# A graph kernel on one core: small norm work, x + b2 and xd moved between VectorE, ScalarE and GpSimd, in a new order of slots

## The chip, the cores and the metric

The kernel runs on one core of a Trainium2 chip. The metric is the device time of one execution in microseconds (us); lower is better. Five engines with their own instruction streams meet at semaphores: TensorE (PE), VectorE (DVE), ScalarE (ACT), GpSimd (POOL) and SyncE (SP), which here issues all DMAs.

## What is computed

For each of 32 graphs g, x[g] and adj[g] are 256 x 256 (fp32). With H = (adj != 0):

```python
# layer 0: hypergraph convolution, relu, layer norm, hypergraph convolution, residual
w = adj[0, :]                                  # first row
Dn = 1 / (H @ w) (0 where H @ w <= 0);  Be = 1 / H.sum(axis=0)
S  = H @ diag(Be) @ H.T
v  = relu(Dn[:, None] * (S @ x @ W1.T) + b1)   # 256 x 512
h  = layer_norm(v) * gamma + beta
y  = Dn[:, None] * (S @ h @ W2.T) + b2 + x
x1 = layernorm(x + y)
# layer 1: A = max(H, I), d = 1/sqrt(A.sum(-1))
x2 = layernorm(x1 + tanh(diag(d) A diag(d) @ x1 @ W + b))
```

## The kernel before

Each fp32 operand of a product is split into a high and a low part (names ending in hi and lo); a product is the sum of the products of parts, so each result in PSUM is copied out by ScalarE (hi) and then subtracted by another engine (lo). The 256 rows are two tiles of 128 partitions, so most steps work on 128x512 elements.

A graph passes through these steps; the names are those of the tiles in the rows:

- adj_t -> Hb (0/1 mask in bf16, VectorE L537) -> HTb (DMA transpose, L240) -> HT (ScalarE L389, which also sums the counts cnt) -> Be, split in Behi and Belo -> HBhi (ScalarE L409), HBlo (GpSimd L277) -> product s -> Shi (L367), Slo (L596).
- x_t -> xhi, xlo (L313); product u = x.T S -> uhi (L415), ulo (L555); products r0, r1 with W1 -> z (L603, L591) -> v = relu(z) -> transposes v0, v1 on TensorE -> vhi, vlo (L507, L515) -> product w with G (W2 with gamma, centred) -> hw (L570, times the reciprocal deviation rs_v) -> hwhi (L363), hwlo (L309) -> product y (with S) -> tile y (L486: times Dn, plus xb = 2 x + b2, L530).
- Norm of y (bn_stats, bn_aggr, then ve_y, rs_y by the power -0.5, nb_y on GpSimd) -> x1 (L429) -> xdhi (L358), xdlo (L583), that is x1 times d -> product z with HT, after HT's diagonal has been raised to 1 (L577, called the HT maximum below) -> zhi (L379), zlo (L479) -> product a with W -> a_pre (L562) -> th (L371) -> res = x1 + th (L317) -> norm -> out_t (L422) -> store.

Every engine runs a hand-written list of steps called a slot, once for each t from -4 to 35. A step of slot t works on graph t + n with its own offset n, so one slot holds one step of each kind for some eight different graphs. The list's order is the order of issue: an engine never passes a step that waits. The middle slots are a loop of four slots per turn. A step looks like this:

```python
if live(t, -1):
    g, j, j2 = t - 1, (k + 3) % 4, (k + 1) % 2
    dve.wait_ge(a_xd, g + 1)
    for c in range(CT):
        last = nc.vector.scalar_tensor_tensor(xdlo[:, j2, c], x1[:, j, c], sc[:, j, 2 + c:3 + c],
                                              xdhi[:, j2, c].bitcast(F32), ALU.mult, ALU.subtract)
    last.then_inc(v_xd, 1)
```

Waits name a semaphore and a count (here: ScalarE has written xdhi of graph g). Buffers of a graph alternate over 2 or 4 copies.

Of the kernel before, what the change touches and what calls it, by code (L numbers as in the profile page):

```python
# [11 lines left out]
EPS = 1e-5  # L12
TINY = 1.2e-38
AHEAD, BEHIND = 4, 4
PEELED = 6
# [3 lines left out]
def bass_resnorm_graph_layers(nc, x, adj, W1, b1, gamma, beta, W2, b2, W, b, out):  # L19
# [8 lines left out]
    FIRST, LAST = -AHEAD, NG - 1 + BEHIND  # L28
# [5 lines left out]
    def once(t, at, step):  # L34

        if isinstance(t, int) and t == at:
            step()
# [21 lines left out]
    with ctx:  # L59
# [3 lines left out]
        def sem(name):  # L63
# [5 lines left out]
        tiny = sb("tiny", [P, CT])  # L69
        eps = sb("eps", [P, CT])  # L70
        minus = sb("minus", [P, CT])
        half_pow = sb("half_pow", [P, 4])
        Wn = sb("Wn", [P, DT, D])
        ones_sq = sb("ones_sq", [P, P])
        g_mean = sb("g_mean", [P, DT])
        g_sum = sb("g_sum", [P, DT])
        b_sum = sb("b_sum", [P, DT])
        W1hi, W1lo = sb("W1hi", [P, DT, DH], F32R), sb("W1lo", [P, DT, DH], F32R)
# [3 lines left out]
        b2_b = sb("b2_b", [P, CT, D])  # L82
        bL_b = sb("bL_b", [P, D])
# [10 lines left out]
        cnt1 = sb("cnt1", [P, 2, CT])  # L94
        Be = sb("Be", [P, 2, CT])
# [6 lines left out]
        sc_mask = sb("sc_mask", [P, 2, CT])  # L102
        sc = sb("sc", [P, 4, 4])
        Dn = sb("Dn", [P, 4, CT])
        uhi, ulo = sb("uhi", [P, 2, DT, C], F32R), sb("ulo", [P, 2, DT, C], F32R)
        z = sb("z", [P, 2, CT, DH])
        v = sb("v", [P, 2, CT, DH])
        W1n = z[:, 0].rearrange("p t (u d) -> p (t u) d", d=D)
        W2n = z[:, 1]
# [8 lines left out]
        ve_y, nm_y, nb_y = (sb(f"{n}_y", [P, 2, CT]) for n in ("ve", "nm", "nb"))  # L118
        x1 = sb("x1", [P, 4, CT, D])
        xdhi, xdlo = sb("xdhi", [P, 2, CT, D], F32R), sb("xdlo", [P, 2, CT, D], F32R)  # L120
        zhi, zlo = sb("zhi", [P, 2, DT, C], F32R), sb("zlo", [P, 2, DT, C], F32R)
        a_pre = sb("a_pre", [P, 2, CT, D])
        th = sb("th", [P, 2, CT, D])
        res = sb("res", [P, 2, CT, D])
        bn_o, ag_o, rs_o = sb("bn_o", [P, 2, CT, 6]), sb("ag_o", [P, 2, CT, 2]), sb("rs_o", [P, 2, CT])
        ve_o, nm_o, nb_o = (sb(f"{n}_o", [P, 2, CT]) for n in ("ve", "nm", "nb"))
# [3 lines left out]
        Gn, Bn = (buf[:].rearrange("p b t d -> p b (t d)") for buf in (th, out_t))  # L130
# [653 lines left out]
```

## Time and profile before

| what | value |
|---|---|
| median of 3 runs | 455.36 us (454.8 to 457.23) |
| the profiled execution, its own time | 455.31 us |
| its span (first to last instruction) | 453.5 us |
| mean granted TensorE clock | 0.976 of full speed |
| busy: PE, DVE, ACT, POOL | 416.4, 406.7, 329.8, 375.1 us |
| instructions | 9634 |

The span leaves out 1.8 us of the profiled execution's own time. An engine is busy while an instruction of its is between start and end; an instruction that has started and waits for a port counts as busy. Columns of the rows below: in a timeline a row is start in us, length in us, engine, line, operation, what it writes and reads, shapes and how many were merged.

### The profile page before, as it was taken

The numbers are of one execution on the slowest core, as the hardware profiler recorded it, in microseconds if no ns is written. First come the engines' busy times: TensorE is split into PE (matmuls) and PEld (weight loads), VectorE is DVE, ScalarE is ACT, GpSimd is POOL, SyncE is SP. The second block draws the span as 40 slices with busy tenths as digits, with TensorE's granted clock in tenths as the row PEclk, the third lists the DMA queues.
The fourth block names the chain that finished last, engine by engine and source line by source line (L and its number), as shares of the span: only waits on it lengthen the run. The fifth ranks groups of instructions, "written<-read, shape, count | busy, mean of one in ns | idle before, by whom it ended". The sixth has DMA issues, their size and how long they took to land.

```text
span 453.5 us, 9634 instructions
## 1 busy us (share of the span) xinstructions
PE 416.4 (92%) x3092; PEld 396.7 (87%) x3092; DVE 406.7 (90%) x1072; ACT 329.8 (73%) x709; POOL 375.1 (83%) x719
## 2 busy tenths in 40 slices
PE   0589999999999999999999999999999999999741
PEld 0568999999999999999999999999999999999731
DVE  0588899999999999999999999999999999999751
ACT  2465666788778887778778788778877887776642
POOL 2536888998999999998999999998999999896543
PEclk9989999999999999999999999999999999999975
DMA  5842222232223233322222333322222332100002
GB/s 160 211 92 62 59 58 59 51 90 59 61 73 81 81 81 81 81 61 56 74 54 81 81 81 81 81 71 52 70 63 69 83 83 58 38 25 24 25 23 69
DMA packets 63896, 32.23 MB, mean 71 GB/s; under 512 B 37504, under 2 KB 63232, under 8 KB 63872
## 3 DMA queue, kind: packets, MB, share of 16 engines
q1 hardware_dynamic: 63872, 31.93, 27.9%
q8 instruction: 12, 0.20, 0.2%
q14 instruction: 12, 0.10, 0.1%
HBM read 19.33 MB, written 8.39 MB: 61 GB/s over the span
## 4 chain that ended last, share of the span: by engine, by line
PE 89%; DVE 3%; SPq 2%; POOL 2%; DMA 2%; ACT 1%; issue 1%; ACTq 0%; POOLq 0%
PE ps L626 82%; PE ps L704 3%; PE ps L711 3%; DMA HTb<-Hb 1%; SPq L240 1%; DMA adj_t<-in_adj_dram 1%; DVE y L486 1%; DVE bn_y L501 0%; DVE vlo L515 0%; POOL rs_o L324 0%; POOL hwlo L309 0%; POOL res L317 0%; ACT x L429 0%; PE ps L651 0%; SPq L199 0%
## 5 line engine op out<-in xcount | busy, mean ns | idle before, releaser
L309 POOL TENSOR_TENSOR hwlo<-hw,hwhi 128x512 fp32r<-128x512 f32 x32 | 47.7, 1492 | 15.4 <-ACT hwhi L363 15.4
L317 POOL TENSOR_TENSOR res<-x,th 128x512 f32<-128x512 f32 x32 | 41.6, 1301 | 8.4 <-ACT th L371 8.4
L429 ACT ACTIVATE x<-y,nb_y,rs_y 128x256 f32<-128x256 f32 x64 | 35.0, 594 | 15.3 <-POOL nb_y L287 15.2
L313 POOL TENSOR_TENSOR xlo<-x_t,xhi 128x512 fp32r<-128x512 f32 x32 | 42.5, 1329 | 0.0
L626 PE MATMUL ps<-Ghi,vhi 128*128 128x256 f32 x256 | 40.7, 281 | 1.7 <-DVE vlo L515 1.7
L626 PE MATMUL ps<-HBhi,HT 128*128 128x258 f32 x128 | 26.6, 290 | 16.5 <-POOL HBlo L277 12.6
L626 PE MATMUL ps<-Glo,vhi 128*128 128x256 f32 x256 | 40.8, 282 | 0.0
L626 PE MATMUL ps<-Ghi,vlo 128*128 128x256 f32 x256 | 40.8, 282 | 0.0
L626 PE MATMUL ps<-W1hi,uhi 128*128 128x512 f32 x128 | 40.4, 397 | 0.0
L626 PE MATMUL ps<-W1lo,uhi 128*128 128x512 f32 x128 | 40.3, 397 | 0.0
L626 PE MATMUL ps<-W1hi,ulo 128*128 128x512 f32 x128 | 40.2, 396 | 0.0
L422 ACT ACTIVATE out_t<-res,nb_o,rs_o 128x256 f32<-128x256 f32 x64 | 35.0, 597 | 4.6 <-POOL nb_o L326 4.5
L379 ACT CAST zhi<-ps 128x512 fp32r<-128x512 f32 x32 | 18.8, 587 | 25.1 <-PE ps L626 24.8
L626 PEld LDWEIGHTS ps<-Ghi,vhi 128*128 128x128 f32 x256 | 34.7, 189 | 2.3 <-DVE vlo L515 1.5
L583 DVE SCALAR_TENSOR_TENSOR xdlo<-x,sc,xdhi 128x256 fp32r<-128x256 f32 x64 | 34.4, 577 | 2.0 <-ACT xdhi L358 2.0
L375 ACT ACTIVATE v<-z 128x512 f32<-128x512 f32 x32 | 20.2, 633 | 20.9 <-DVE z L591 20.9
L277 POOL TENSOR_TENSOR HBlo<-HT,Belo 128x512 fp32r<-128x512 f32 x32 | 33.3, 1041 | 2.5
L626 PEld LDWEIGHTS ps<-HBhi,HT 128*128 128x128 f32 x128 | 20.3, 194 | 16.7 <-issue 12.6
L626 PEld LDWEIGHTS ps<-Glo,vhi 128*128 128x128 f32 x256 | 34.9, 188 | 0.0
L626 PEld LDWEIGHTS ps<-Ghi,vlo 128*128 128x128 f32 x256 | 34.8, 188 | 0.0
L409 ACT ACTIVATE HBhi<-HT,Behi 128x256 fp32r<-128x256 f32 x64 | 29.2, 504 | 6.7 <-POOL Behi L334 6.7
L415 ACT CAST uhi<-ps 128x512 fp32r<-128x512 f32 x32 | 18.8, 587 | 19.1 <-PE ps L626 19.1
(118 smaller groups left out, 1562.6 us busy)
## 6 DMA issues: line engine op xcount, KB each, us to landing
adj_t<-in_adj_dram SPq DMA_DIRECT2D x32, 256.0 KB, 2.9
x_t<-in_x_dram SPq DMA_DIRECT2D x32, 256.0 KB, 2.9
out_dram<-out_t SPq DMA_DIRECT2D x32, 256.0 KB, 2.2
wd_t<-in_adj_dram SPq DMA_DIRECT2D x64, 1.0 KB, 2.0
HTb<-Hb SPq DMA_TRANSPOSE x64, 2.7
z<-in_L_gnn_W_dram SPq DMA_DIRECT2D x2, 512.0 KB, 4.5
b_b<-in_L_gnn_b_dram SPq DMA_DIRECT2D x2, 256.0 KB, 6.0
x<-in_L_gnn_gamma_dram SPq DMA_DIRECT2D x1, 256.0 KB, 5.6
```

What stands on the lines that cost most here:

```text
L277: nc.gpsimd.tensor_tensor(HBlo[:, j2, :, 0:C], HT[:, j].bitcast(F32), Belo[:, j2].unsqueeze(2).to_broadcast([P, CT, C]), ALU.mult).then_in ...
L309: nc.gpsimd.tensor_tensor(hwlo[:, j2], hw[:, j2], hwhi[:, j2].bitcast(F32), ALU.subtract).then_inc(g_w, 1)
L313: nc.gpsimd.tensor_tensor(xlo[:, j2], x_t[:, j], xhi[:, j2].bitcast(F32), ALU.subtract).then_inc(g_x, 1)
L317: nc.gpsimd.tensor_tensor(res[:, j2], x1[:, j], th[:, j2], ALU.add).then_inc(g_res, 1)
L375: nc.scalar.activation(v[:, j2, 1], z[:, j2, 1], ACT.Relu).then_inc(a_relu1, 1)
L379: nc.scalar.copy(zhi[:, j2].rearrange("p t c -> p (t c)"), ps[:, Z_BANK]).then_inc(a_z, 1)
L409: last = nc.scalar.activation(HBhi[:, j2, e, 0:C], HT[:, j, e].bitcast(F32), ACT.Copy, scale=Behi[:, j2, e:e + 1].bitcast(F32))
L415: nc.scalar.copy(uhi[:, j2].rearrange("p t c -> p (t c)"), ps[:, U_BANK]).then_inc(a_u, 1)
L422: last = nc.scalar.activation(out_t[:, j2, c], res[:, j2, c], ACT.Identity, bias=nb_o[:, j2, c:c + 1], scale=rs_o[:, j2, c:c + 1])
L429: last = nc.scalar.activation(x1[:, j, c], y[:, j2, c], ACT.Identity, bias=nb_y[:, j2, c:c + 1], scale=rs_y[:, j2, c:c + 1])
L583: last = nc.vector.scalar_tensor_tensor(xdlo[:, j2, c], x1[:, j, c], sc[:, j, 2 + c:3 + c], xdhi[:, j2, c].bitcast(F32), ALU.mult, ALU.sub ...
L626: last = nc.tensor.matmul(out_ap, left(q), right(q), start=(n == 0), stop=(n == total - 1))
```

## The change

- xb becomes x + b2/2 and moves from VectorE to GpSimd (one 128x512 add); y is then half of its old value, and its norm uses EPS/4. W2 and beta are halved beforehand to fit. b2 is halved once.
- xdlo moves from VectorE to GpSimd (128x512). For it VectorE writes a new tile xd = (y - mean) * (rs_y * d), two tensor_scalar of 128x256 with per-partition scalars, and ScalarE's xdhi becomes one copy of xd (128x512). x1 no longer comes before xd.
- Tiny (128x2) steps leave GpSimd for VectorE: the + EPS of the three norms, nb_y and nb_o, Behi and Belo; the powers -1 of Be and Dn become VectorE's reciprocal. GpSimd keeps the four powers -0.5 (now 128x2 each) and gets rsd = rs_y * d.
- TensorE transposes z in place of v, and relu comes after the transpose: vhi is a relu, vlo is scalar_tensor_tensor (max, subtract) where it was tensor_tensor. ScalarE still makes v for the statistics.
- Every engine's slot has a new order and new offsets, t runs from -6 to 37, seven slots are peeled ahead of the loop where it was six. W2, gamma and beta are loaded before the first adj.
- All products of TensorE stay in number and shape.

The core of the diff (VectorE and GpSimd):

```diff
-AHEAD, BEHIND = 4, 4
-PEELED = 6
+FIRST = -6
+AHEAD, BEHIND = 6, 6
+PEELED = 7
...
-                    nc.vector.scalar_tensor_tensor(xb[:, j2], x_t[:, j], 2.0, b2_b[:], ALU.mult, ALU.add).then_inc(v_xb, 1)
+                    nc.gpsimd.tensor_tensor(xb[:, j2], x_t[:, j], b2h_b[:], ALU.add).then_inc(g_xb, 1)
...
-                        last = nc.vector.scalar_tensor_tensor(xdlo[:, j2, c], x1[:, j, c], sc[:, j, 2 + c:3 + c],
-                                                              xdhi[:, j2, c].bitcast(F32), ALU.mult, ALU.subtract)
+                    pool.wait_ge(a_xd, g + 1)
+                    nc.gpsimd.tensor_tensor(xdlo[:, j2], xd[:, j2], xdhi[:, j2].bitcast(F32), ALU.subtract).then_inc(g_xd, 1)
+                    dve.wait_ge(g_rsd, g + 1)
+                    for c in range(CT):
+                        last = nc.vector.tensor_scalar(xd[:, j2, c], y[:, j2, c], ag_y[:, j2, c, 0:1], rsd[:, j2, c:c + 1],
+                                                       ALU.subtract, ALU.mult)
+                    last.then_inc(v_xd, 1)
...
-                    nc.gpsimd.tensor_tensor(ve_y[:, j2], ag_y[:, j2, :, 1], eps[:], ALU.add).then_inc(g_ey, 1)
+                    nc.vector.tensor_scalar(ve_y[:, j2], ag_y[:, j2, :, 1], EPS / 4, None, ALU.add).then_inc(v_epy, 1)
+                    nc.gpsimd.tensor_tensor(rsd[:, j2], rs_y[:, j2], dinv[:, j], ALU.mult).then_inc(g_rsd, 1)
```

VectorE before, in the later part of a slot (hw, the HT maximum, xdlo, the two halves of z and Slo between them):

```order
L570 SCALAR_TENSOR_TENSOR hw<-ps,rs_v,bW_b 128x256 [waits v_rstd,hw_in_psum]
L570 SCALAR_TENSOR_TENSOR hw<-ps,rs_v,bW_b 128x256
L577 TENSOR_TENSOR HT<-HT,ident 128x2x128 [waits s_in_psum]
L583 SCALAR_TENSOR_TENSOR xdlo<-x,sc,xdhi 128x256 [waits xd_hi]
L583 SCALAR_TENSOR_TENSOR xdlo<-x,sc,xdhi 128x256
L591 SCALAR_TENSOR_TENSOR z<-ps,Dn,b_b 128x512 [waits dn_ready,r_in_psum1]
L596 TENSOR_TENSOR Slo<-ps,Shi 128x512 [waits s_hi]
L603 SCALAR_TENSOR_TENSOR z<-ps,Dn,b_b 128x512 [waits o_bn,r_in_psum0]
```

Neither norm steps of 128x2 nor xd stand here before. VectorE after, in the later part of a slot (Behi and Belo are the split reciprocal count, ve_y the variance of y plus EPS/4, nb_y the shift for x1):

```order
L562 TENSOR_SCALAR Behi<-icnt 128x2 [waits cnt_inverse]
L566 TENSOR_SCALAR ve_y<-ag_y 128x2 [waits y_stats]
L570 SCALAR_TENSOR_TENSOR Belo<-icnt,Behi 128x2 [waits be_hi]
L579 SCALAR_TENSOR_TENSOR nb_y<-ag_y,rs_y 128x2
L593 SCALAR_TENSOR_TENSOR hw<-ps,rs_v,bW_b 128x256 [waits hw_in_psum,v_rstd]
L593 SCALAR_TENSOR_TENSOR hw<-ps,rs_v,bW_b 128x256
L604 TENSOR_TENSOR zlo<-ps,zhi 128x512 [waits z_hi]
L609 TENSOR_SCALAR Hb<-adj_t 128x512 [waits adj_in0]
L616 SCALAR_TENSOR_TENSOR z<-ps,Dn,b_b 128x512 [waits dn_ready,r_in_psum0]
L622 TENSOR_SCALAR xd<-y,ag_y,rsd 128x256 [waits y_rstd_dinv]
L622 TENSOR_SCALAR xd<-y,ag_y,rsd 128x256
L426 SCALAR_TENSOR_TENSOR z<-ps,Dn,b_b 128x512 [waits r_in_psum1]
```

The small steps have come in, xdlo has gone, and xd stands between the two halves of z, waiting for rsd of the same slot, which in turn is made from this slot's ve_y. The HT maximum stands five rows ahead of this piece, right before the aggregation of y.

GpSimd before, in the later part of a slot, from the row ahead of hwlo to res:

```order
L305 TENSOR_TENSOR Dn<-sc,sc_mask 128x2 [waits scalars_powered]
L309 TENSOR_TENSOR hwlo<-hw,hwhi 128x512 [waits hw_hi]
L313 TENSOR_TENSOR xlo<-x_t,xhi 128x512 [waits x_hi]
L317 TENSOR_TENSOR res<-x,th 128x512 [waits tanh_done]
```

GpSimd after, from res of one slot to xdlo of the next (the first HBlo and HBhi are two columns of w, the second HBlo is the 128x512 one):

```order
L288 TENSOR_TENSOR res<-x,a_pre 128x512 [waits tanh_done]
L292 TENSOR_TENSOR rs_y<-ve_y,half_pow 128x2 [waits y_var_eps]
L298 TENSOR_TENSOR HBlo<-wd_t,HBhi 128x2 [waits w_hi]
L303 TENSOR_TENSOR rsd<-rs_y,dinv 128x2 [waits y_rstd]
L307 TENSOR_TENSOR HBlo<-HT,Belo 128x2x256 [waits be_lo]
L315 TENSOR_TENSOR hwlo<-hw,hwhi 128x512 [waits hw_hi]
L319 TENSOR_TENSOR rs_o<-ve_o,half_pow 128x2 [waits o_var_eps]
L264 TENSOR_TENSOR HBhi<-wd_t,ones_sq 128x2 [waits wd_in1]
L268 TENSOR_TENSOR xdlo<-xd,xdhi 128x512 [waits xd_hi]
```

The four long steps res, HBlo, hwlo and xdlo stand around the small rs_y, rsd and rs_o; xb and xlo follow behind xdlo.

## Rows read from the trace of the kernel before

**Rows 1.** The page's first part: busy time, share of the span, instructions.
```profile
PE 416.4 (92%) x3092; PEld 396.7 (87%) x3092; DVE 406.7 (90%) x1072; ACT 329.8 (73%) x709; POOL 375.1 (83%) x719
```

**Rows 2.** Busy time by stretch: PE, PEld, DVE, ACT, POOL; clock, DMA, GB/s.
```profile
60.00:400.00 340.00, 340.00 (x2572) 325.97 (x2571) 332.22 (x880) 270.99 (x587) 312.64 (x584) 1.00 0.28 70
```

**Rows 3.** Chain that ended last: start us, us, what.
```profile
17.62 0.92 ACT HT L389 x4
...
21.75 4.01 PE ps L626 x14
...
33.26 8.27 PE ps L626 x56
...
44.53 9.19 PE ps L626 x64
...
423.82 3.12 PE ps L626 x24
```

**Rows 4.** Timeline of VectorE, one slot of the middle.
```profile
207.19 0.14 DVE L494 TENSOR_SCALAR sc_mask<-ps 128x2 f32<-128x2 f32 x1
207.26 0.14 DVE L495 SCALAR_TENSOR_TENSOR sc_in<-wd_t,ps 128x2 f32<-128x2 f32 x1
...
208.58 0.68 DVE L515 TENSOR_TENSOR vlo<-ps,vhi 128x512 fp32r<-128x512 f32 x1
...
209.91 0.67 DVE L530 SCALAR_TENSOR_TENSOR xb<-x_t,b_b 128x512 f32<-128x512 f32 x1
210.50 0.41 DVE L537 TENSOR_SCALAR Hb<-adj_t 128x512 bf16<-128x512 f32 x1
...
214.12 0.87 DVE L583 SCALAR_TENSOR_TENSOR xdlo<-x,sc,xdhi 128x256 fp32r<-128x256 f32 x2
215.01 0.75 DVE L591 SCALAR_TENSOR_TENSOR z<-ps,Dn,b_b 128x512 f32<-128x512 f32 x1
```

**Rows 5.** Timelines of VectorE and GpSimd at 61.6 and 158 us.
```profile
61.63 1.92 DVE L583 SCALAR_TENSOR_TENSOR xdlo<-x,sc,xdhi 128x256 fp32r<-128x256 f32 x2
...
61.92 1.34 POOL L309 TENSOR_TENSOR hwlo<-hw,hwhi 128x512 fp32r<-128x512 f32 x1 [0.89 <-ACT hwhi L363]
...
158.14 1.04 POOL L277 TENSOR_TENSOR HBlo<-HT,Belo 128x512 fp32r<-128x512 f32 x1
...
158.83 0.90 DVE L530 SCALAR_TENSOR_TENSOR xb<-x_t,b_b 128x512 f32<-128x512 f32 x1
...
159.14 0.64 POOL L282 TENSOR_TENSOR ve_y<-ag_y,eps 128x2 f32<-128x2 f32 x1
```

**Rows 6.** VectorE's lines in numbers: duration ns min/median/max, first and last start.
```profile
L583 DVE SCALAR_TENSOR_TENSOR xdlo<-x,sc,xdhi x64: 467/475/1602, 49.3 to 437.4; 128x256 fp32r<-128x256 f32 x64
...
L464 DVE TENSOR_SCALAR res<-ones_sq,b_sum x2: 283/794/1304, 23.2 to 23.4; 128x128 f32<-128x128 f32 x2
```

**Rows 7.** Timeline around 22 to 25 us, VectorE and GpSimd.
```profile
22.43 0.88 DVE L461 TENSOR_SCALAR th<-th,g_mean 128x512 f32<-128x512 f32 x2
...
23.32 1.32 POOL L313 TENSOR_TENSOR xlo<-x_t,xhi 128x512 fp32r<-128x512 f32 x1
```

**Rows 8.** Timelines of TensorE, ScalarE and GpSimd, one slot of the middle.
```profile
208.17 0.40 PE L626 MATMUL ps<-Shi,xhi 128*128 128x256 f32 x2
...
209.61 0.62 PE L626 MATMUL ps<-Ghi,vhi 128*128 128x256 f32 x4
...
209.81 0.59 ACT L415 CAST uhi<-ps 128x512 fp32r<-128x512 f32 x1 [0.83 <-PE ps L626]
210.29 1.09 ACT L422 ACTIVATE out_t<-res,nb_o,rs_o 128x256 f32<-128x256 f32 x2
...
214.90 0.64 ACT L371 ACTIVATE th<-a_pre 128x512 f32<-128x512 f32 x1
...
211.63 0.70 POOL L293 TENSOR_TENSOR rs_v<-ve_v,half_pow 128x2 f32<-128x2 f32 x1
...
217.38 1.30 POOL L317 TENSOR_TENSOR res<-x,th 128x512 f32<-128x512 f32 x1
```

More of the change, by code:

```diff
@@ L605, in slot @@
                 if live(t, -3):
                     g, j2 = t - 3, (k + 1) % 2
-                    if not live(t, 1):
+                    if not live(t, 2):
                         dve.wait_ge(v_bno, g + 1)
@@ new lines, in slot @@
+                if at(t, -2):
+                    dve.wait_ge(w1_hi, 1)
+                    nc.vector.tensor_tensor(W1lo[:], ps[:, T1_BANK[0]:T1_BANK[0] + 2, 0:DH], W1hi[:].bitcast(F32),
+                                            ALU.subtract).then_inc(w1_lo, 1)
+                if live(t, 1):
+                    g, j2 = t + 1, (k + 1) % 2
+                    if not live(t, 0):
+                        dve.wait_ge(v_bv1, g + 1)
+                    for c in range(CT):
+                        last = nc.vector.bn_aggr(ag_v[:, j2, c], bn_v[:, j2, c])
+                    last.then_inc(v_agv, 1)
@@ new lines, in slot @@
+                if live(t, 0):
+                    g, j2 = t, k % 2
+                    if not live(t, 1):
+                        dve.wait_ge(v_bny, g + 1)
+                    for c in range(CT):
+                        last = nc.vector.bn_aggr(ag_y[:, j2, c], bn_y[:, j2, c])
+                    last.then_inc(v_agy, 1)
+                if live(t, -3):
+                    g, j2 = t - 3, (k + 1) % 2
+                    dve.wait_ge(v_ago, g + 1)
+                    nc.vector.tensor_scalar(ve_o[:, j2], ag_o[:, j2, :, 1], EPS, None, ALU.add).then_inc(v_epo, 1)
@@ new lines, in slot @@
+                if at(t, -3):
+                    dve.wait_ge(s_id, 7)
+                    for o in range(DT):
+                        last = nc.vector.tensor_scalar(b_sq[:, o], ones_sq[:], b_sum[:, o:o + 1], None, ALU.mult)
+                    last.then_inc(b_c, 1)
+                if live(t, -1):
+                    g, j2 = t - 1, (k + 1) % 2
+                    nc.vector.scalar_tensor_tensor(nb_y[:, j2], ag_y[:, j2, :, 0], -1.0, rs_y[:, j2], ALU.mult,
+                                                   ALU.mult).then_inc(v_nby, 1)
@@ L697, in slot @@
                     last.then_inc(p_y, 1)
-                once(t, -1, wait_constants)
+                if live(t, -1):
+                    g, j, j2 = t - 1, (k + 3) % 4, (k + 1) % 2
+                    pe.wait_ge(g_xd, g + 1)
+                    for d in range(DT):
+                        cs = slice(d * P, (d + 1) * P)
+                        last = product(ps[:, Z_BANK, d * C:(d + 1) * C],
+                                       [(lambda q: xdhi[:, j2, q, cs], lambda q: HT[:, j, q]),
+                                        (lambda q: xdlo[:, j2, q, cs], lambda q: HT[:, j, q])], CT)
+                    last.then_inc(p_z, 1)
@@ new lines, in slot @@
+                if live(t, 2):
+                    g, j, j2 = t + 2, (k + 2) % 4, k % 2
+                    pe.wait_ge(v_s, g + 1)
+                    for d in range(DT):
+                        cs = slice(d * P, (d + 1) * P)
+                        last = product(ps[:, U_BANK, d * C:(d + 1) * C],
+                                       three(lambda q: xhi[:, j2, q, cs], lambda q: xlo[:, j2, q, cs],
+                                             lambda q: Shi[:, j, q], lambda q: Slo[:, j, q]), CT)
+                    last.then_inc(p_u, 1)
@@ new lines, in slot @@
+                if live(t, 1):
+                    g, j2 = t + 1, (k + 1) % 2
+                    pe.wait_ge(v_v0, g + 1)
+                    for c in range(CT):
+                        cs = slice(c * P, (c + 1) * P)
+                        last = product(ps[:, W_BANK, c * D:(c + 1) * D],
+                                       three(lambda q: vhi[:, j2, q, cs], lambda q: vlo[:, j2, q, cs],
+                                             lambda q: Ghi[:, q], lambda q: Glo[:, q]), HT_)
+                    last.then_inc(p_w, 1)
```

865 lines of the change are left out of this document (407 added, 458 removed).

## Prediction, made before the changed kernel ran

> **What bounds the kernel now.** I read the busy shares first [rows 1]: TensorE and VectorE are both near 90%, so the stretches decide. Between 60 and 400 us TensorE is busy for 340.00 of 340.00 us at full clock; VectorE for 332.22, GpSimd for 312.64 [rows 2]. So the middle is TensorE's, and no other engine's saving can shorten it. The chain of waits gives the pace [rows 3]: product w of graph 0 starts at 33.26, of graph 1 at 44.53, of graph 31 at 423.82; that is (423.82 - 44.53)/30 = 12.64 us per slot. VectorE's busy time per slot is 332.22/340 x 12.64 = 12.35, so it has 0.29 us to spare. What can be won lies at the edges: 44.5 us ahead of w of graph 1, and 29.7 behind w of graph 31. The question for the middle is whether anything now takes more than 12.64 per slot.
>
> **VectorE's own work.** Start to start, xb takes 0.59 (209.91 to 210.50), the xdlo pair 0.89 (214.12 to 215.01), a small step 0.07 (207.19 to 207.26) [rows 4]. Removed: 0.59 + 0.89 + 0.07 (sc_mask) = 1.55. Added: ten small steps x 0.07 = 0.70. Five of the new order's steps wait for a result written one or two rows earlier on VectorE itself (y behind bn_v, ve_v, the HT maximum behind bn_y, Behi, Belo); a small one lasts 0.14 but lets the next begin after 0.07, so each such wait loses about 0.09: 0.46. Two vlo become the other form: 0.75 for z against 0.68 for vlo [rows 4], 2 x 0.07 = 0.14. xd is two tensor_scalar of 128x256 with per-partition scalars: 128x512 takes 0.48 (0.88 for two that overlap [rows 7]) and 128x128 takes 0.283 [rows 6], so 0.35 each and 0.60 for both with an overlap of 0.08. Sum: 12.35 - 1.55 + 0.70 + 0.46 + 0.14 + 0.60 = 12.70. Busy time counts the tail of an instruction behind which the engine waited, so the work itself is rather 12.2; I take 12.2 to 12.7. By itself that about fits 12.64.
>
> **Waits for GpSimd.** This is the dearest part. Rows show that some VectorE and GpSimd instructions exclude each other. The xdlo pair from 61.63 took 1.92 where 0.87 is usual: hwlo of GpSimd began at 61.92 between its two instructions, and the second waited until it ended [rows 4, 5]; up to 1602 ns stand for one xdlo of 475 [rows 6]. xb from 158.83 took 0.90 instead of 0.67 since HBlo (158.14 to 159.18) was running, and GpSimd's next, ve_y, then took 0.64 for want of xb's end [rows 5]. A tensor_scalar with a per-partition scalar is in it too: two of 128x128, begun 23.2 and 23.4, took 283 and 1304 ns, with xlo (23.32, 1.32) come in between [rows 6, 7]. From xb: whoever is first keeps the other out until 0.1 to 0.15 before its own end, and whoever asked first is next. I use 0.13.
>
> The Trainium skill ("SBUF — State Buffer", section "Who interferes with whom") says it of VectorE instructions with two SBUF inputs, and of tensor_scalar that uses both ports: the second to issue is fully blocked until the first finishes. The trace agrees, but for the 0.13; counted to the full end, the three waits below would be 0.39 longer and the slot 14.4.
>
> Before, GpSimd's long steps stand where VectorE rarely needs the port. Now look at xd. It waits for rsd; on GpSimd the 128x512 HBlo stands directly behind rsd and hwlo behind that, so by the time xd may start HBlo has begun. If VectorE asks during HBlo, its first xd gets in at HBlo's end, hwlo asked meanwhile, and the second waits another 1.2. If VectorE is later, it meets hwlo. Either way 0.4 to 1.6 us, which VectorE has not got, so VectorE falls behind and the slot becomes longer than TensorE's.
>
> **The new period.** With VectorE behind, I follow the loop that then closes, from the end of the second xd:
> - xdhi on ScalarE 0.04 + 0.62 (between out_t's and th's forms, th 0.64 [rows 8]); xdlo on GpSimd 0.07 + 1.30 as xlo (1.32 [rows 7]): 2.03.
> - TensorE: u is 12 narrow matmuls in 1.44 (208.17 to 209.61 [rows 8]), z 8 of them, 0.96 + 0.04, then u 1.44: 4.47.
> - ScalarE: uhi starts 0.20 behind (209.81), out_t 0.48 later, takes 1.15; HT 0.86 (0.92 to its end [rows 3]); th 0.64: 7.80. GpSimd's res starts 0.07 later, keeps the port 1.30 - 0.13: 9.04 [rows 8].
> - VectorE in that time does z, bn_o, bn_v, nb_o, Slo, a_pre, vlo, the statistics, y, ulo, bn_y: 8.2 (an estimate: its 12.2 less 4.0 from the maximum to xd), and comes to the HT maximum 0.4 after res has started; waits 0.8 until 9.04. From there the maximum 0.34, aggregation 0.15 and five small steps with a wait, 0.32, to ve_y: 9.85.
> - ve_y 0.19, rs_y and two small steps 0.97 (0.70 for the power [rows 8]), HBlo 1.04 - 0.13 with Hb waiting for it 0.45 and then holding GpSimd for 0.27 (0.41 [rows 4] less 0.14): 12.19. hwlo 1.29 (1.34 less 0.05 of waiting [rows 5]) - 0.13: 13.35. xd, which has waited 0.4: 0.67 to the end of its second: **14.0**.
>
> The waits in it (0.8, 0.45, 0.4, nb_o 0.06) put on VectorE's 12.2 also give 13.9. TensorE then waits 1.3 per slot. In 24 slots (graph offsets all live) the period is 14.0; in the first three and the last three, without xdlo, res or Hb, I take 12.6, or 75.8 for six. From w of graph 1 to w of graph 31: 24 x 14.0 + 75.8 = 411.8, against 379.3: **+32.5**.
>
> **The edges.** W2, gamma and beta (1 MB) now come before adj, so the first s starts some 2 us later than now. But the second one needn't hold up TensorE: today HT of graph 1, begun at 17.62 when its transpose had landed behind the weights' loads, leads to s at 21.75 [rows 3], and r, z and the G transposes follow it. In the new order u and r of graph 0 and then s go first, the G work is long done, and w of graph 0 starts at some 29 where it was 33.26; w of graph 1 at 39.5 instead of 44.53: **-5**, an estimate by placing the first rows, between -2 and -6.5. At the end, from w of graph 31 on, x1 (two, in series) leaves the chain and rsd, xd, xdhi, xdlo stand for nb_y, x1, xdhi, xdlo: **-0.3**. SP's loads: adj and x are asked for a slot earlier against their use than now, and x's buffer is freed by GpSimd's xb in place of VectorE's; a load has a whole slot for it, so I cost this at nothing. If that cover went, Hb would be late and the masks of the next graph with it.
>
> The sum: 455.31 + 32.5 - 5 - 0.3 = **482.5**. The profiled execution's 455.31 is the median of 455.36 within 0.05, so it needs no correction.
>
> **The rivals.**
> - *Shorter loop.* The HT maximum is 0.4 late for res by sums of eight us each. If it comes first and small steps get by, only Hb's, xd's and nb_o's waits stay: 12.2 + 0.9 = 13.1 to 13.3 per slot: 24 x 13.2 + 75.8 - 379.3 = +13, less 5.3: 463. For it: the narrow margin. Against: the small steps right behind the maximum (ve_o, Behi, Belo, nb_y) then meet res themselves. No row has such a small step against a long GpSimd one, so each may cost 0 or up to 1.17.
> - *TensorE keeps the pace.* If xd's or GpSimd's steps fall so that no wait is over the spare time, the period stays 12.64 and only the edges count: 455.3 - 5.3 = 450, faster. For it: VectorE's port-taking work falls from 0.59 + 0.89 + 0.67 to 0.60 + 0.67 plus small ones; three long waits of xdlo today cost nothing. Against: xd can't start before HBlo has. It decides if VectorE's waits per slot stay under about 0.4.
> - *Worse:* HBlo splits the xd pair from time to time (another 1.2), period 14.5: 494.
>
> **How the numbers follow.** The loop of 14.0 gets 0.45, the shorter loop 0.27, TensorE's pace 0.20, worse 0.08. The range reaches from the edge of TensorE's case, 449 with the larger gain at the edges, to 490 (14.3 per slot). The loop's own range is 470 to 490. About 0.5% is what a measurement of this kernel can tell from no change. Faster by over that is TensorE's case, nearly whole, and a little of the shorter loop: 0.2; within it 0.05; slower 0.75.
>
> **What would show it.** In the middle: TensorE idle 0.5 to 1.4 us per slot, mostly at z or u; VectorE's busy share at 97% or more with xd's longest over 1 us and the HT maximum near 1.2 us instead of 0.42; GpSimd's xdlo released by ScalarE's xdhi. At the start w of graph 0 near 29 us. I am wrong if xd's median is 0.35 and TensorE is still at 100% in the middle; then the port waits were mis-placed. If the pace is over 12.64 but the HT maximum takes 0.42, the loop is another one.

## The result, and the profile after the change

The changed kernel takes 493.72 us (median of 4 runs, 493.62 to 494.7) against 455.74 (4 runs, 454.8 to 457.23): 1.083 times as long, 95% interval 1.080 to 1.086. The forecast was 482.5 with a range up to 490; slower was right, the size was 11 us short. The profiled execution took 494.7, the longest of the four; its span is 492.9.

The page's busy line, and below it the stretch that answers to [rows 2]:

```profile
PE 427.5 (87%) x3092; PEld 391.5 (79%) x3092; DVE 457.3 (93%) x1327; ACT 313.4 (64%) x677; POOL 348.5 (71%) x430
```

```profile
60.00:400.00 340.00, 314.16 (x2307) 288.26 (x2305) 334.44 (x976) 228.34 (x498) 256.68 (x310) 1.00 0.24 63
```

TensorE had 340.00 of 340.00 and now has 314.16; VectorE has 334.44. The same TensorE work is spread over a longer span, and it is VectorE that sets the pace: it is busy for 98% of this stretch. Where product w starts (a timeline of TensorE; Ghi x vhi is its first matmul), for graphs 1, 4, 28 and 31:

```profile
42.17 0.63 PE L635 MATMUL ps<-Ghi,vhi 128*128 128x256 f32 x4
...
81.99 0.63 PE L635 MATMUL ps<-Ghi,vhi 128*128 128x256 f32 x4
...
422.84 0.63 PE L635 MATMUL ps<-Ghi,vhi 128*128 128x256 f32 x4
...
462.62 0.74 PE L635 MATMUL ps<-Ghi,vhi 128*128 128x256 f32 x4
```

From w of graph 1 to w of graph 31 it is 420.45 us, where [rows 3] have 379.29. The 24 slots between graphs 4 and 28 take (422.84 - 81.99)/24 = 14.20 each, and the first three and last three 39.82 and 39.78, that is 13.3 each. (In the kernel before, the slots between the same graphs take (387.28 - 82.64)/24 = 12.69 each.) One slot of the middle, VectorE (start, length, engine, line, operation, out<-in):

```profile
146.35 1.04 DVE L622 TENSOR_SCALAR xd<-y,ag_y,rsd 128x256 f32<-128x256 f32 x2
...
149.23 0.20 DVE L441 SCALAR_TENSOR_TENSOR nb_o<-ag_o,rs_o 128x2 f32<-128x2 f32 x1
...
155.59 0.42 DVE L534 TENSOR_TENSOR HT<-HT,ident 128x256 fp32r<-128x256 f32 x1
...
156.09 1.22 DVE L546 TENSOR_SCALAR ve_o<-ag_o 128x2 f32<-128x2 f32 x1
157.23 0.15 DVE L550 RECIPROCAL icnt<-cnt 128x2 f32<-128x2 f32 x1
...
159.15 0.87 DVE L609 TENSOR_SCALAR Hb<-adj_t 128x512 bf16<-128x512 f32 x1
```

and GpSimd beside it:

```profile
145.45 1.47 POOL L315 TENSOR_TENSOR hwlo<-hw,hwhi 128x512 fp32r<-128x512 f32 x1
...
155.99 1.29 POOL L288 TENSOR_TENSOR res<-x,a_pre 128x512 f32<-128x512 f32 x1 [0.97 <-ACT a_pre L353]
...
158.69 1.04 POOL L307 TENSOR_TENSOR HBlo<-HT,Belo 128x512 fp32r<-128x512 f32 x1
```

Read them side by side. ve_o is two numbers per partition and lasts 1.22 us: it is issued 0.10 behind res and ends 0.03 behind it. Hb lasts 0.87 where [rows 4] have 0.41: HBlo is running. The xd pair lasts 1.04 while hwlo runs. None of this is idle time in the profile: a blocked instruction counts as busy, so VectorE reads 93% and 14.20 us of slot hold some 12.4 us of work. In the slot shown ve_o is the one that meets res. In the 24 slots it is ve_o in 18, Behi in 5 and the HT maximum in one, which is why the mean of ve_o below is under its 1.22. The same in numbers, VectorE's groups between 82 and 423 us (busy us, mean ns of one | idle before):

```profile
L622 DVE TENSOR_SCALAR xd<-y,ag_y,rsd 128x256 f32<-128x256 f32 x48 | 25.1, 561 | 0.0
L546 DVE TENSOR_SCALAR ve_o<-ag_o 128x2 f32<-128x2 f32 x24 | 23.0, 958 | 0.0
L609 DVE TENSOR_SCALAR Hb<-adj_t 128x512 bf16<-128x512 f32 x24 | 20.9, 870 | 0.0
...
L562 DVE TENSOR_SCALAR Behi<-icnt 128x2 fp32r<-128x2 f32 x24 | 8.6, 359 | 0.0
```

Against what they take unblocked in the runs below (ve_o 135, Behi 170, Hb 410, nb_o 145 ns, the xd pair 0.74 us), the waits per slot are ve_o 0.82, Behi 0.19, Hb 0.46, xd 0.30, nb_o 0.05: 1.82. 14.20 less 1.82 is 12.4 us of own work, in which 0.2 us of idling for its own results is counted. What TensorE waits for in that stretch (us in all, times, longest):

```profile
PE ps L635 <- DVE zlo L604: 15.8, 24, 0.8
PE ps L745 <- DVE z L426: 10.9, 24, 0.5
```

### The profile page after: what moved, and what is told of

Read it like the earlier page. It is cut to its first block, busy times and chain, and to the rows that moved or that the text cites. A ratio compares the mean times of both kernels' runs of the same rounds, so it can differ in the third digit from the quotient of the medians.

```text
span 492.9 us, 9405 instructions
## 1 busy us (share of the span) xinstructions
PE 427.5 (87%) x3092; PEld 391.5 (79%) x3092; DVE 457.3 (93%) x1327; ACT 313.4 (64%) x677; POOL 348.5 (71%) x430
## 4 chain that ended last, share of the span: by engine, by line
DVE 81%; PE 6%; issue 5%; DMA 2%; ACT 2%; SPq 1%; POOL 1%; DVEq 0%; POOLq 0%; ACTq 0%
DVE xd L622 7%; DVE y L495 6%; DVE ve_o L546 5%; DVE a_pre L452 5%; PE ps L635 5%; DVE bn_y L526 4%; DVE z L616 4%; DVE Hb L609 4%; DVE bn_v L486 4%; DVE z L426 4%; DVE ulo L516 4%; DVE bn_o L432 4%; DVE bn_v L437 3%; DVE vlo L458 3%; DVE zlo L604 3%
## 5 line engine op out<-in xcount | busy, mean ns | idle before, releaser
L363 ACT CAST hwhi<-hw 128x512 fp32r<-128x512 f32 x32 | 19.8, 618 | 73.5 <-DVE hw L593 73.5
L288 POOL TENSOR_TENSOR res<-x,a_pre 128x512 f32<-128x512 f32 x32 | 41.8, 1305 | 31.8 <-ACT a_pre L353 31.7
L284 POOL TENSOR_TENSOR rs_v<-ve_v,half_pow 128x2 f32<-128x2 f32 x32 | 22.4, 701 | 54.4 <-DVE ve_v L512 54.4
L268 POOL TENSOR_TENSOR xdlo<-xd,xdhi 128x512 fp32r<-128x512 f32 x32 | 41.0, 1282 | 12.8 <-ACT xdhi L381 12.8
L635 PE MATMUL ps<-Whi,zhi 128*128 128x256 f32 x128 | 29.1, 310 | 23.5 <-DVE zlo L604 23.5
L635 PEld LDWEIGHTS ps<-Whi,zhi 128*128 128x128 f32 x128 | 19.7, 192 | 36.4 <-DVE zlo L604 36.3
L315 POOL TENSOR_TENSOR hwlo<-hw,hwhi 128x512 fp32r<-128x512 f32 x32 | 46.1, 1441 | 2.2 <-ACT hwhi L363 2.2
L332 ACT CAST uhi<-ps 128x512 fp32r<-128x512 f32 x32 | 18.8, 588 | 37.0 <-PE ps L635 37.0
L276 POOL TENSOR_TENSOR xb<-x_t,b_b 128x512 f32<-128x512 f32 x32 | 41.5, 1298 | 0.0
L622 DVE TENSOR_SCALAR xd<-y,ag_y,rsd 128x256 f32<-128x256 f32 x64 | 37.2, 620 | 0.4 <-POOL rsd L303 0.4
```

The costliest lines, as they stand in the source:

```text
L268: nc.gpsimd.tensor_tensor(xdlo[:, j2], xd[:, j2], xdhi[:, j2].bitcast(F32), ALU.subtract).then_inc(g_xd, 1)
L276: nc.gpsimd.tensor_tensor(xb[:, j2], x_t[:, j], b2h_b[:], ALU.add).then_inc(g_xb, 1)
L288: nc.gpsimd.tensor_tensor(res[:, j2], x1[:, j], th[:, j2], ALU.add).then_inc(g_res, 1)
L315: nc.gpsimd.tensor_tensor(hwlo[:, j2], hw[:, j2], hwhi[:, j2].bitcast(F32), ALU.subtract).then_inc(g_w, 1)
L622: last = nc.vector.tensor_scalar(xd[:, j2, c], y[:, j2, c], ag_y[:, j2, c, 0:1], rsd[:, j2, c:c + 1], ALU.subtract, ALU.mult)
L635: last = nc.tensor.matmul(out_ap, left(q), right(q), start=(n == 0), stop=(n == total - 1))
```

## The experiments

Theory 1 is the forecast's: VectorE stands still because one of its instructions and a long one of GpSimd exclude each other. Rival 2: VectorE's own work, with its new small steps, fills the slot. Rival 3: the loop through u, uhi, out_t, HT, th and res is the limit by its lengths. An edit is made to the changed kernel unless something else is said. "Period" is the mean distance of two starts of product w between graphs 4 and 28, as in the 14.20 above; the 14.26 of the expectations is the length of most of these slots. Where no range stands beside a time, the kernel ran once.

### GpSimd's long steps cut short

```diff
-nc.gpsimd.tensor_tensor(res[:, j2], x1[:, j], th[:, j2], ALU.add).then_inc(g_res, 1)
+nc.gpsimd.tensor_tensor(res[:, j2, 0, 0:2], x1[:, j, 0, 0:2], th[:, j2, 0, 0:2], ALU.add).then_inc(g_res, 1)
```

and the same for xdlo, xb, xlo, hwlo and HBlo.

> GpSimd's six long steps (xdlo, xb, xlo, res, HBlo, hwlo) work on 2 columns in place of 512; the rest of those tiles keeps a constant, so the low parts, the residual sum and x + b2 are left out. Every step, wait and order stays. Theory 1 (VectorE stands still because a long GpSimd step holds the port; per slot 1.08 for ve_o behind res, 0.46 for Hb behind HBlo, 0.32 for xd behind hwlo, 0.05 for nb_o): the waits go, the period falls from 14.26 to TensorE's 12.65, ve_o, Hb and xd take 0.13, 0.41 and 0.70. Rival 2 (VectorE's own work with its ten new small steps and waits for its own results fills the slot): Hb and xd get short but the period stays at 13.5 or more with VectorE over 97% busy. Rival 3 (the loop through u, uhi, out_t, HT, th, res is the limit by its lengths, not by the port): res is 1.1 shorter in it, so the period falls by about that, to 13.1 to 13.2, and TensorE still waits for zlo and z.

Measured: 445.74 us, period 12.60. TensorE is busy all of the middle again:

```profile
100.00:380.00 280.00, 280.00 (x2138) 268.45 (x2137) 273.30 (x912) 214.55 (x467) 98.19 (x287) 1.00 0.27 73
```

VectorE does all it does in the changed kernel, at a period 1.6 us shorter; per slot it is busy 12.30 and idle 0.30. Rival 2 falls. Then res alone:

> Only GpSimd's res works on 2 columns in place of 512 (the residual sum is left out, the norm works on a constant). Theory 1: only ve_o's wait of 1.08 goes; Hb's and xd's stay about as they are: period 13.1 to 13.3, some 27 us less in all. Rival 2: less than 0.3 per slot. Rival 3: like theory 1 here, 13.1 to 13.3.

Measured: 461.33 us, period 13.16 (the timeline has 0.15 for ve_o, 0.86 for Hb and 1.05 for the xd pair). One port wait of 1.0 removed, 1.0 less per slot. That doesn't part theory 1 from rival 3, since res is shorter here and no longer in the way. Nor does the next run, by its own expectation; the one with split small steps does.

### res moved, its work kept

ScalarE's th goes ahead of uhi, GpSimd's res ahead of rs_v; res gets four buffers.

```diff
-        res = sb("res", [P, 2, CT, D])
+        res = sb("res", [P, 4, CT, D])
...
+                if live(t, -2):
+                    g, j, j2 = t - 2, (k + 2) % 4, k % 2
+                    pool.wait_ge(a_th, g + 1)
+                    nc.gpsimd.tensor_tensor(res[:, j], x1[:, j], th[:, j2], ALU.add).then_inc(g_res, 1)
                 if live(t, 1):
                     g, j2 = t + 1, (k + 1) % 2
                     pool.wait_ge(v_epv, g + 1)
```

> Of the reordering only the part about res: th ahead of uhi on ScalarE, res ahead of rs_v on GpSimd, four buffers of res; Hb and xd stay. Theory 1: the small steps from ve_o to Behi take 0.13 to 0.17, Hb's 0.46 and xd's 0.32 stay, period about 13.2, as with res cut to two columns. Rival 2: period stays over 14. Rival 3 says 13.2 too, since res is no more behind out_t and HT.

Measured: 463.97 us, period 13.16. As expected to 0.04, with res at full length and the small steps short (busy us, mean ns of one | idle before; VectorE between 100 and 400 us, GpSimd over the whole span):

```profile
L564 DVE TENSOR_SCALAR Behi<-icnt 128x2 fp32r<-128x2 f32 x23 | 3.9, 170 | 0.0
L548 DVE TENSOR_SCALAR ve_o<-ag_o 128x2 f32<-128x2 f32 x23 | 3.1, 136 | 0.0
```

```profile
L284 POOL TENSOR_TENSOR res<-x,a_pre 128x512 f32<-128x512 f32 x32 | 41.4, 1294 | 7.6 <-ACT a_pre L334 7.6
```

Two moved steps win back 29.8 us of the 38.0.

### Small steps of one column

```diff
-nc.vector.tensor_scalar(ve_o[:, j2], ag_o[:, j2, :, 1], EPS, None, ALU.add).then_inc(v_epo, 1)
+for c in range(CT):
+    last = nc.vector.tensor_scalar(ve_o[:, j2, c:c + 1], ag_o[:, j2, c, 1:2], EPS, None, ALU.add)
+last.then_inc(v_epo, 1)
```

> The small steps ve_o, Behi, ve_y and Belo of 128x2 are each two of 128x1; nothing else is changed, and there are four more instructions in VectorE's slot. In the bench a tensor_scalar of 128x1 took 0.15 while GpSimd's 128x512 ran, the 128x2 one 1.00. Theory 1: ve_o and Behi take 0.15 each and no longer stand behind res; Belo (two SBUF inputs, one column, not measured) passes or waits for the rest of res, some 0.7. Period 13.3 to 13.5 if all pass (14.26 - 1.08 + 4 x 0.07), 14.0 if Belo waits. Rival 2: 14.5, four instructions more. Rival 3: 14.2 to 14.3.

Measured: 484.3 us, period 13.81, between my two cases. The timeline of VectorE, and below it GpSimd's res:

```profile
154.72 0.18 DVE L547 TENSOR_SCALAR ve_o<-ag_o 128x1 f32<-128x1 f32 x2
154.82 0.16 DVE L552 RECIPROCAL icnt<-cnt 128x2 f32<-128x2 f32 x1
154.89 0.14 DVE L559 SCALAR_TENSOR_TENSOR Dn<-ps,idn 128x2 f32<-128x2 f32 x1
155.01 0.22 DVE L565 TENSOR_SCALAR Behi<-icnt 128x1 fp32r<-128x1 f32 x2
155.15 0.21 DVE L571 TENSOR_SCALAR ve_y<-ag_y 128x1 f32<-128x1 f32 x2
155.26 0.62 DVE L577 SCALAR_TENSOR_TENSOR Belo<-icnt,Behi 128x1 f32<-128x1 f32 x2
```

```profile
154.31 1.49 POOL L288 TENSOR_TENSOR res<-x,a_pre 128x512 f32<-128x512 f32 x1 [0.66 <-ACT a_pre L353]
```

Nothing in the loop of rival 3 is touched, and res even lasts longer, yet the slot is 0.4 shorter: rival 3 falls. ve_o, Behi and ve_y pass beside res, and Belo, with two SBUF inputs, stands at one column too, for the rest of res, some 0.5.

### One step moved at a time

Hb alone, from behind zlo to behind bn_y:

> Only Hb of VectorE moved, from behind zlo to behind bn_y, where GpSimd waits for th. Theory 1: Hb takes 0.41 instead of 0.87, the period falls by 0.46 to 13.8, less what the later HT maximum loses more behind res. Rivals 2 and 3: no change, since neither the sum of the work nor the loop through res is touched.

Measured: 493.95 us, period 14.17. Hb takes 0.42 as forecast, and nothing is won. The xd pair pays:

```profile
159.59 1.66 DVE L624 TENSOR_SCALAR xd<-y,ag_y,rsd 128x256 f32<-128x256 f32 x2
```

```profile
158.47 1.04 POOL L307 TENSOR_TENSOR HBlo<-HT,Belo 128x512 fp32r<-128x512 f32 x1
159.47 1.30 POOL L315 TENSOR_TENSOR hwlo<-hw,hwhi 128x512 fp32r<-128x512 f32 x1
```

In the changed kernel xd comes 0.90 behind hwlo's start (146.35 and 145.45) and waits for the rest of it. With Hb gone from ahead of it, it comes 0.12 behind (159.59 and 159.47) and waits for nearly all of it. My 13.8 had left that out. xd alone:

> Only xd of VectorE moved, from behind z to behind hw, and GpSimd's rs_o from behind hwlo to between rsd and HBlo, so that xd meets a power instead of HBlo or hwlo. Theory 1: the xd pair takes 0.7 instead of 1.04; zlo, Hb and z come 0.65 later, so Hb meets hwlo instead of HBlo, or gets by. If it gets by 13.6, if it waits for the rest of hwlo 14.2 or more: a moved step is worth what it leaves, not what it was freed from. Rivals 2 and 3: 14.26 as before.

Measured: 511.04 us, period 14.44, the slowest of all. The xd pair takes 0.74, Hb 0.67, and nb_o, 0.20 before, takes 0.72: it now meets xdlo. VectorE is also idle for 0.14 more per slot, most of it for rsd ahead of xd. The upper of my two cases was 14.2 "or more". In the start two slots take 17.3 and 17.0, where rs_o, which is to shield xd, doesn't exist yet for the first graphs (that this is the cause wasn't tried by itself). In both kernels ve_o still stands behind res. With it there, a step freed from one long neighbour lands on the next.

### All placed together, three times

> All work is done; only the order differs from the changed kernel. ScalarE's th comes ahead of uhi, GpSimd's res ahead of rs_v (with four buffers of res), Hb of VectorE behind bn_y, xd behind hw, and GpSimd's rs_o between rsd and HBlo. So each of the three port waits should find GpSimd idle or in a power. Theory 1: ve_o, Hb and xd take 0.13, 0.41 and 0.7; period 12.65 to 12.9, the whole 445 to 460. Rival 2: period over 13.5, the whole over 475. Rival 3: res is out of the loop, period 12.65 to 13.2.

Measured: 485.4 us (482.8 to 485.72, 4 runs), ratio to before 1.062 (1.057 to 1.068), period 13.54. ve_o, Hb and xd take 0.14, 0.43 and 0.74 as forecast; the forecast period doesn't hold. It lies in rival 2's band, but with VectorE busy for 12.98 of 13.54, so its work doesn't fill the slot here either. And this order is 21 us slower than moving res alone: three waits gone, others come in. nb_o takes 0.72 behind xdlo; TensorE waits for zlo (13.4 us between 100 and 380); and Wlo, GpSimd's step done once in slot 1, puts three long steps in a row there:

```profile
61.42 2.38 DVE L608 TENSOR_SCALAR xd<-y,ag_y,rsd 128x256 f32<-128x256 f32 x2 [1.38 <-POOL rsd L303]
```

```profile
59.79 1.30 POOL L294 TENSOR_TENSOR Wlo<-Wn,Whi 128x512 fp32r<-128x512 f32 x1
...
61.34 1.04 POOL L313 TENSOR_TENSOR HBlo<-HT,Belo 128x512 fp32r<-128x512 f32 x1
62.34 1.31 POOL L321 TENSOR_TENSOR hwlo<-hw,hwhi 128x512 fp32r<-128x512 f32 x1
```

xd waits 1.38 for rsd behind Wlo, then its first half for HBlo and its second for hwlo; that slot takes 18.8 us. The second order:

> All work is done. Beyond the reordering before: zhi ahead of uhi on ScalarE and zlo behind bn_y on VectorE, so that TensorE doesn't wait for zlo; nb_o behind Slo, into the stretch in which GpSimd computes the power dinv (it took 0.72 behind xdlo); Hb behind the HT maximum; y no longer waits for bn_v; Wlo of GpSimd, done once, behind rs_v and not ahead of HBlo, where xd took 2.38. Theory 1: VectorE's slot is its own work, 12.4, TensorE sets 12.6 again, and the whole is 440 to 452, at or below the kernel before. Rival 2: period 13 or more.

Measured: 463.13 us (462.62 to 463.5, 4 runs), ratio 1.017 (1.013 to 1.020), period 12.94. In the middle no VectorE instruction stands for more than 0.06 behind GpSimd. It missed by 0.3 per slot: TensorE's s waits for HBlo, which stands behind rs_o, in about half of the slots, and VectorE for Shi (0.33) and uhi (0.22) behind it.

```profile
156.23 0.48 PE L640 MATMUL ps<-HBhi,HT 128*128 128x258 f32 x2 [0.15 <-POOL HBlo L314]
```

The third puts HBlo into GpSimd's wait for ve_y:

> All work is done. Beyond the second reordering: HT and HBhi ahead of out_t on ScalarE; icnt, Dn, Behi and Belo ahead of bn_y on VectorE; HBlo on GpSimd right behind rs_v, into its wait of 1.8 for ve_y; ve_y ahead of the HT maximum and Hb. So s no longer waits for HBlo (0.15 to 0.3 per slot), and in the first slots, where rs_o does not exist yet, xd meets nothing (2.40 instead of 0.73 in three slots). Theory 1: TensorE busy all of the middle, period 12.6 to 12.7, the first slots 3 to 4 us shorter, 447 to 454 in all, below the kernel before.

Measured: 455.7 us (453.31 to 456.69, 10 runs), ratio 0.9995 (0.997 to 1.002), period 12.71:

```profile
100.00:380.00 280.00, 280.00 (x2115) 266.65 (x2115) 274.78 (x906) 209.09 (x462) 236.63 (x287) 1.00 0.26 72
```

All 38 us are back with the same division of the work; only the order within the slots differs. TensorE sets the pace as in [rows 2], and at the pace of the kernel before (12.69 between the same graphs). One port wait is left, ve_o's with a mean of 459 ns, and costs nothing since VectorE has room. My band was 447 to 454: the period is 12.71 and not 12.6, product w of graph 0 starts at 33.66 (31.77 in the changed kernel), and the slot with Wlo still takes 14.02. Its start mended:

```diff
-                if at(t, -3):
+                if at(t, -5):
                     sp.dma_start(W1n[:], W1.rearrange("(t p) d -> p t d", p=P)).then_inc(s_w1, 16)
...
-                if at(t, 1):
+                if at(t, 0):
                     pool.wait_ge(ww_hi, 1)
                     nc.gpsimd.tensor_tensor(Wlo[:], Wn[:], Whi[:].bitcast(F32), ALU.subtract).then_inc(ww_lo, 1)
```

> All work is done. The third reordering with its start mended: W1's load behind the first x load, two slots earlier (its transposes waited 2.07 for it), and Whi and Wlo, done once, a slot earlier (the slot with Wlo took 14.02 in place of 12.6). The period of 12.70 is TensorE's and stays. Expected: product w of graph 0 at 31.5 instead of 33.66, that slot 1.3 shorter, the whole 3 to 3.5 less than the third reordering: 451.5 to 452.5, 0.7% faster than the kernel before. If the start is bound by something else than W1's load, 454 to 455.

Measured: 456.53 us (453.86 to 458.04, 12 runs), ratio 0.9999 (0.998 to 1.002). Wrong. W1's load was what the start waited for: w of graph 0 starts 2.90 earlier, at 30.76, w of graph 1 at 41.15. But the next slot takes 16.55 instead of 12.3, since Wlo, now in slot 0, stands ahead of HBlo:

```profile
44.56 1.30 POOL L291 TENSOR_TENSOR Wlo<-Wn,Whi 128x512 fp32r<-128x512 f32 x1
45.81 0.46 POOL L295 TENSOR_TENSOR HBlo<-wd_t,HBhi 128x2 fp32r<-128x2 f32 x1
46.22 1.22 POOL L300 TENSOR_TENSOR HBlo<-HT,Belo 128x512 fp32r<-128x512 f32 x1
...
48.33 1.27 POOL L322 TENSOR_TENSOR hwlo<-hw,hwhi 128x512 fp32r<-128x512 f32 x1
```

rsd is late by that, and xd meets hwlo (1.66 from 48.41). No version that does all the work beats the kernel before. Why TensorE's own period is 12.71 here (12.69 in the kernel before) and 12.60 with GpSimd's short steps, busy all the time in all three, is open.

### The disputed cost by itself

```python
ins = nc.vector.tensor_copy(small[:, 0:1], ps[:, 0:1])       # tells GpSimd to start its step
nc.vector.tensor_copy(delay[:], ps[:, 0:256])                # 0.42 us, PSUM source
vector_ops()[i][1]()                                         # the instruction under test
```

> No graph work at all: x is copied to the output, and beside it VectorE issues one instruction each time about 0.4 us into a GpSimd tensor_tensor of 128x512 (length 1.2), into a GpSimd power of 128x2 (0.7), and with GpSimd idle; 14 kinds of VectorE instruction, three times each. Theory 1: tensor_scalar with source and result in SBUF waits until GpSimd's 128x512 step ends however small it is (128x2 takes 0.8 to 1.0 instead of 0.13), reciprocal perhaps too, and scalar_tensor_tensor and tensor_tensor with two SBUF inputs; those with PSUM as a source don't. None waits for the power. Rival: small steps go through, and ve_o's 1.22 in the changed kernel is another wait (for its own result or for a semaphore); then all 128x2 kinds take 0.13 to 0.2 here.

One line each: duration ns min/median/max of nine, three of them beside GpSimd's 128x512, three beside the power, three alone:

```profile
L34 DVE TENSOR_SCALAR small<-p x9: 169/169/1071, 3.2 to 122.8; 128x2 f32<-128x2 f32 x9
...
L35 DVE TENSOR_SCALAR small<-p x9: 153/154/155, 8.1 to 124.9; 128x1 f32<-128x1 f32 x9
...
L36 DVE RECIPROCAL small<-p x9: 166/166/167, 12.7 to 127.1; 128x2 f32<-128x2 f32 x9
...
L37 DVE SCALAR_TENSOR_TENSOR small<-p,q x9: 160/161/994, 17.3 to 129.3; 128x2 f32<-128x2 f32 x9
...
L39 DVE TENSOR_SCALAR small<-ps x9: 159/160/161, 27.0 to 133.6; 128x2 f32<-128x2 f32 x9
...
L42 DVE BATCH_NORM_STATS2 bn<-p x9: 427/427/429, 40.8 to 143.8; 128x6 f32<-128x256 f32 x9
...
L43 DVE TENSOR_SCALAR r<-p x9: 426/427/1258, 45.4 to 146.8; 128x512 f32<-128x512 f32 x9
```

A maximum far over the median is a block, a flat triple is none. Theory 1 holds, and the rival falls: two columns wait like 512 (0.83 us each, 1000 less 169 and 1258 less 427, when issued 0.29 us into GpSimd's step). Reciprocal, which it had as "perhaps", doesn't wait. The second bench varies GpSimd's side:

> No graph work: x is copied to the output. The same bench with other kinds: VectorE's tensor_scalar of 128x2, 128x3 and 128x2 with stride, scalar_tensor_tensor and tensor_tensor of 128x1, the two-scalar tensor_scalar of 128x256 that makes xd, a copy of 128x512, and a tensor_scalar that writes to PSUM, each into GpSimd's tensor_tensor, tensor_scalar, copy and memset of 128x512 and a power of 128x64. Theory 1: two SBUF inputs are blocked even at one column (Belo of 128x1 took up to 0.7 in the kernel with split steps), everything else is free only if it has one column or a PSUM side; all GpSimd kinds with 512 elements block, a power doesn't at any width. Rival: the block depends on GpSimd's instruction having two inputs, so its tensor_scalar, copy and memset block nobody.

VectorE's duration in ns (median of three), issued 0.28 to 0.31 us into GpSimd's instruction; in brackets that one's own length. The column of the power shows what each takes unblocked. tensor_scalar of 128x3 and of a strided 128x2 took what 128x2 takes, tensor_tensor of 128x1 what scalar_tensor_tensor takes:

| VectorE | tensor_tensor (1261) | tensor_scalar (1488) | copy (613) | memset (524) | power 128x64 |
|---|---|---|---|---|---|
| tensor_scalar 128x2 | 1000 | 350 | 332 | 240 | 169 |
| scalar_tensor_tensor 128x1 | 990 | 340 | 320 | 160 | 160 |
| two-scalar tensor_scalar 128x256 | 1122 | 472 | 455 | 413 | 413 |
| copy 128x512 | 1258 | 606 | 589 | 497 | 427 |
| tensor_scalar to PSUM, 128x512 | 695 | 695 | 695 | 695 | 695 |

Neither side of the expectation holds whole. One-input GpSimd steps do block, against the rival; but its tensor_scalar of 1.49 us blocks for about 0.2 from then on and is free for its last 0.8, which theory 1 had not; and memset delays tensor_scalar of 128x2 and copy by 70 ns and leaves scalar_tensor_tensor alone. The two-scalar form waits 0.07 to 0.12 less than tensor_scalar of 128x2 in each column.

## Why the prediction was right in kind and short in size

The time lies 3.7 us over the top of the range. What failed is the count of VectorE's waits, in two places. The one behind res was put at 0.8 on the HT maximum, with the small steps behind it passing free (0.32 for five of them); and the six slots at the edges were put at 12.6 each, free of waits. The runs show the maximum passing, the small steps waiting for 1.01 us per slot, and 13.3 per edge slot. The start, forecast 2.6 us too short, comes on top.

- **VectorE becomes the bound by port waits, not by its work**: right. Its own work is 12.4 (forecast 12.2 to 12.7).
- **Three of the four waits of the slot.** Hb behind HBlo: forecast 0.45, measured 0.46. xd behind hwlo: 0.4, measured 0.30. nb_o: 0.06, measured 0.05.
- **The wait behind res**: right in place of time, wrong in the step and the size. I had the HT maximum 0.4 late for res, waiting 0.8. It gets in 0.4 ahead of res, and the small steps behind it stand: 1.01 per slot (ve_o and Behi). The prediction said of them that "each may cost 0 or up to 1.17"; the bench gives 0.83 when issued 0.29 into the long step, the slot shown 1.08 when issued 0.10 into it.
- **Its own sign** said: "If the pace is over 12.64 but the HT maximum takes 0.42, the loop is another one." That came true: the maximum has a median of 0.42. VectorE isn't held by a loop that closes through res and the maximum. It goes through its list nearly without idling (0.2 per slot), and the slot is its work plus its port waits, the sum that the prediction had as its cross-check (13.9). That 0.8 behind res and 1.01 lie so close is in part luck. The other signs held: VectorE over 97% busy, an xd of 1.38, TensorE idle 1.1 per slot, though at zlo and z and not at u.
- **The term of the sum that failed** is "24 x 14.0 + 75.8". The 24 slots took 14.20, that is +4.9 (the waits 1.82 in place of 1.71, the rest of the slot 12.38 in place of the 12.2 to which they were added); the six at the edges 79.6 instead of 75.8, +3.8, since I had costed them as if free of waits. They aren't: at the end a ve_o of 1.14 and xd pairs of 1.58 and 1.64 stand in the chain (440.05, 443.77 and 468.31). The two together are 8.7 of the 12.2 by which the profiled execution, at 494.7, is over the forecast.
- **The pace of 12.64** was an average over slots with the short last one (11.11) in it; between graphs 4 and 28 the kernel before takes 12.69. So VectorE had 0.3 to spare as forecast, and nothing else hangs on it.
- **The start**: forecast -5, measured 44.53 - 42.17 = -2.4, +2.6. I placed the first rows and passed over W1's load, issued at 12.63 where it was at 7.57; TensorE waits for it. How long differs between kernels with the same loads: with res moved the wait is 0.34 and w of graph 1 begins at 40.69, with Hb moved there is none and it begins at 41.98. So the load accounts for a part of the 2.6, and the rest is open:

```profile
19.28 1.94 PE L657 MATMUL ps<-ident,z 128*128 128x128 f32 x8 [1.80 <-DMA z<-in_L_gnn_W_dram]
```

- **The end**: from w of graph 31 on 30.3 us, forecast 29.4: +0.9. So 482.5 + 4.9 + 3.8 + 2.6 + 0.9 = 494.7, the profiled time; the median of the four is 1.0 less.
- **The range** ended at 14.3 per slot, which holds the slot; it had nothing for the edge slots, the start and the end, each of which came out longer than forecast.
- **Rivals.** *Shorter loop* (13.2) had its condition met by half: the HT maximum does come first, but the small steps don't get by. *TensorE keeps the pace* needed waits under 0.4 per slot; they are 1.8. *Worse*, at 494, is where it landed, without its mechanism: its period was 14.5 from a split xd pair, and the pair takes 1.04 in the slot shown, where a split one takes 1.66 in the kernel with Hb moved. That its number fits is luck.

The Trainium skill ("SBUF — State Buffer", section "Who interferes with whom") names two SBUF inputs and two-port tensor_scalar as what contends, and says that two inputs contend with GpSimd's reads only; the table agrees, memset leaving scalar_tensor_tensor at 160 ns. That a two-port form needs something to split in its outermost dimension is in "VectorE: DVE Perf Modes", section "Mode 2×_2P": a tensor_scalar of 128x1 passed at 154 ns, and 128x3 waited like 128x2 (999 ns). The "fully blocked until the first finishes" that the prediction took over doesn't hold for every GpSimd step: its tensor_scalar of 1.49 us let VectorE in after 0.46.

## What to carry to other kernels

When small VectorE steps are moved next to GpSimd's long ones, count them as candidates for a wait of the whole long step, whatever their size, and ask of each: does it have two SBUF inputs, or is it a tensor_scalar or copy from SBUF to SBUF of more than one column? Don't judge by the busy share, in which the wait hides; look for an instruction with a mean far over its minimum. Then start with the longest wait: moving res alone brought 29.8 us. Moving Hb or xd alone, with that wait left, brought nothing (493.95) or cost 17 us (511.04), and all three together were 21 us slower than res alone, since new neighbours met. After each order look again at what every long step now meets; two more rounds of that brought the rest of the 38 us.

## What the runs showed of the hardware that was not expected

- A VectorE tensor_scalar of 128x2, issued 0.29 us into a GpSimd tensor_tensor of 128x512, waits 0.83 us (1000 against 169 ns); one of 128x1 doesn't wait (154 ns), nor do reciprocal of 128x2 (166) and bn_stats of 128x256 (427) from SBUF, nor anything with a PSUM source or result that was tried (159 to 161, 692, 695).
- A GpSimd power of 128x64 takes 10.55 us and holds nobody up at 0.28 us into it, and GpSimd's tensor_scalar of 128x512 lets VectorE in 0.46 us after its start. tensor_tensor holds it to some 0.15 from its end.
- GpSimd's tensor_copy of 128x512 takes 613 ns where its tensor_scalar takes 1488.
